# Later starts for layer 3's experts, shifted norms and sorts, and a first Silu

### What is the reference?

```python
for l in range(4):
    xn = layernorm(x)
    s = mixer[l](xn)        # 0: sine attention, 1: clustered local attention, 2: gated scan, 3: causal attention
    g = silu(ffn[l](xn))    # 0: top 2 of 8 experts, weighted; 1: one expert by a key; 2: ternary dense;
    x = x + s * g           # 3: top 2 of 8 experts, relu(x @ w1 + b1) @ w2 + b2, summed
```

### What was edited?

The first tile of layer 3's first half of experts is placed at step 14.853 in place of 14.45, that of the second half at 19.191 in place of 18.4; their ends stay at 17.9 and 22.4. Norms, sorts and combinations of several groups get other places, most by less than 0.1 step; the block of layer 0's group 5 goes from 7.2 to 7.877, behind that of group 6. Ahead of its first item ScalarE runs one Silu on one column. `-` is before, `+` is after.

```diff
-EXPERTS = [((0, 0), 2.35, 4.4), ((0, 1), 4.4, 6.6), ((1, 0), 6.9, 8.9), ((1, 1), 10.0, 12.4), ((3, 0), 14.45, 17.9),
-           ((3, 1), 18.4, 22.4)]
-DISPATCH = [(0, 0, 1.55), (0, 1, 3.3), (1, 0, 6.4), (1, 1, 9.6), (3, 0, 13.6), (3, 1, 17.65)]
-SECOND_AT = [9.2, 10.2, 11.2, 12.2, 13.2, 14.2, 15.2, 16.2]
+EXPERTS = [((0, 0), 2.35, 4.396), ((0, 1), 4.4, 6.6), ((1, 0), 6.9, 8.882), ((1, 1), 10.049, 12.4), ((3, 0), 14.853, 17.9),
+           ((3, 1), 19.191, 22.4)]
+DISPATCH = [(0, 0, 1.55), (0, 1, 3.391), (1, 0, 6.4), (1, 1, 9.6), (3, 0, 13.6), (3, 1, 17.65)]
+SECOND_AT = [9.2, 10.2, 11.2, 12.21, 13.2, 14.2, 15.2, 16.2]
...
-CHAIN = [(0.3, routed(0, 1))] + [(0.55 + 0.3 * (g - 2), joined((0, normed(0, g)), (3, routed(0, g)))) for g in range(2, 4)]
-CHAIN += [(1.75 + 0.3 * (g - 4), joined((0, normed(0, g)), (3, routed(0, g)))) for g in range(4, 8)]
-CHAIN += [(0.05, routed(0, 0)), (1.4, sorting(0, 0)), (3.15, sorting(0, 1))]
-CHAIN += [(at, layer_block(0, g)) for g, at in enumerate((4.55, 4.9, 5.25, 5.6, 6.75, 7.2, 7.65, 8.2))]
-CHAIN += [(6.3, sorting(1, 0)), (9.2, sorting(1, 1))]
+CHAIN = [(0.3, routed(0, 1))] + [(0.567 + 0.3 * (g - 2), joined((0, normed(0, g)), (3, routed(0, g)))) for g in range(2, 4)]
+CHAIN += [(1.75 + 0.226 * (g - 4), joined((0, normed(0, g)), (3, routed(0, g)))) for g in range(4, 8)]
+CHAIN += [(0.069, routed(0, 0)), (1.386, sorting(0, 0)), (3.15, sorting(0, 1))]
+CHAIN += [(at, layer_block(0, g)) for g, at in enumerate((4.55, 4.929, 5.25, 5.481, 6.75, 7.877, 7.675, 8.2))]
+CHAIN += [(6.3, sorting(1, 0)), (9.107, sorting(1, 1))]
 CHAIN += [(at, second_block(g)) for g, at in enumerate(SECOND_AT)]
-CHAIN += [(13.5, sorting(3, 0)), (17.5, sorting(3, 1))]
-CHAIN += [(at, combined(3, g)) for g, at in enumerate((18.0, 18.4, 19.2, 20.2, 22.45, 22.7, 23.2, 25.0))]
+CHAIN += [(13.464, sorting(3, 0)), (17.5, sorting(3, 1))]
+CHAIN += [(at, combined(3, g)) for g, at in enumerate((18.072, 18.4, 19.218, 20.2, 22.45, 22.7, 23.2, 25.0))]
...
             act.wait_ge(prepared, 1)
+
+            me.own(go(gam[:, 0:1], rounder[:, :], ACT.Silu))
             for item in order("ACT"):
```

More of the change, by code:

```diff
@@ L286 @@
+CHAIN += [(6.3, sorting(1, 0)), (9.107, sorting(1, 1))]
 CHAIN += [(at, second_block(g)) for g, at in enumerate(SECOND_AT)]
-CHAIN += [(13.5, sorting(3, 0)), (17.5, sorting(3, 1))]
-CHAIN += [(at, combined(3, g)) for g, at in enumerate((18.0, 18.4, 19.2, 20.2, 22.45, 22.7, 23.2, 25.0))]
-CHAIN += [(at + 0.4, [(0, ("st", 3, g, 0))]) for g, at in enumerate((18.0, 18.4, 19.2, 20.2, 22.45, 22.7, 23.2, 25.0))]
-CHAIN += [(8.6, [(0, ("gs", 2, 0, 0)), (3, ("bc", 2, 0, 0)), (6, ("quant", 2, 0, 0))])]
+CHAIN += [(13.464, sorting(3, 0)), (17.5, sorting(3, 1))]
@@ L295 @@
+CHAIN += [(at, combined(3, g)) for g, at in enumerate((18.072, 18.4, 19.218, 20.2, 22.45, 22.7, 23.2, 25.0))]
+CHAIN += [(at + 0.424, [(0, ("st", 3, g, 0))]) for g, at in enumerate((18.105, 18.4, 19.2, 20.179, 22.45, 22.77, 23.177, 25.02))]
+CHAIN += [(8.575, [(0, ("gs", 2, 0, 0)), (3, ("bc", 2, 0, 0)), (6, ("quant", 2, 0, 0))])]
 OFFSETS = {}
```

### What does the profiler show before the change?

The page is one execution under the profiler, slowest core; times in us unless marked ns, Lnnn a source line. Parts: engine busy times, 40 slices in busy tenths (PEclk is TensorE's granted clock), DMA queues, the critical chain, the costliest instruction groups (busy, mean ns, idle before and its releaser), DMA issues.

```text
span 1925.7 us, 35233 instructions
## 1 busy us (share of the span) xinstructions
PE 1597.5 (83%) x13418; PEld 1179.9 (61%) x13500; DVE 1100.0 (57%) x2653; ACT 928.7 (48%) x1454; POOL 543.7 (28%) x592
## 2 busy tenths in 40 slices
PE   4676878677766788989989897979999977999977
PEld 2343666565555566657767665657777745777754
DVE  4665764466565557656564757464645653554454
ACT  3886555454466454333545342334445433554533
POOL 0016246333345231041111101530221173331133
PEclk8556897786788788888999998879999987999977
DMA  8002344432334222021222000132323224443311
GB/s 233 8 9 71 119 128 157 125 114 86 115 105 131 84 90 74 12 78 55 92 67 86 17 2 7 37 94 84 115 95 123 99 77 132 133 139 127 104 33 39
DMA packets 112805, 168.22 MB, mean 87 GB/s; under 512 B 13824, under 2 KB 85376, under 8 KB 112512
## 3 DMA queue, kind: packets, MB, share of 16 engines
q0 software_dynamic: 34336, 125.07, 20.1%
q1 hardware_dynamic: 78304, 40.90, 7.3%
HBM read 134.47 MB, written 31.46 MB: 86 GB/s over the span
## 4 chain that ended last, share of the span: by engine, by line
PE 50%; DVE 21%; issue 11%; POOL 7%; DMA 6%; ACT 5%; SPq 1%; DVEq 0%; POOLq 0%; ACTq 0%
PE ring L864 10%; PE ring L893 7%; PE ring L1004 7%; PE py L925 6%; PE ring L1013 5%; POOL sorted_x L755 4%; DMA wbuf<-in_we,widx 3%; DVE probs L1498 3%; PE ring L838 2%; POOL ybuf L785 2%; PE ring L839 2%; ACT probs L1090 2%; PE ring L899 2%; DVE mx L1506 2%; PE ring L985 1%
## 5 line engine op out<-in xcount | busy, mean ns | idle before, releaser
L766 POOL DMA_INDIRECT wbuf<-in_we,widx x202 | 194.4, 962 | 637.1 <-DVE yo L1473 405.0
L1102 ACT ACTIVATE probs<-ring 128x1024 f32<-128x1024 f32 (+1 forms) x256 | 235.0, 918 | 263.9 <-PE ring L893 263.3
L1004 PE MATMUL ring<-xsT,wbuf 128*128 128x128 f32 x1616 | 246.0, 301 | 74.3 <-DMA wbuf<-in_we,widx 65.5
L1004 PEld LDWEIGHTS ring<-xsT,wbuf 128*128 128x128 f32 x1616 | 224.2, 213 | 95.8 <-issue 82.4
L893 PE MATMUL ring<-additive 128*128 128x256 bf16 (+2 forms) x942 | 235.4, 326 | 14.2 <-issue 14.2
L1145 ACT ACTIVATE hT<-ring,wbuf 128x128 f32<-128x128 f32 x496 | 141.4, 369 | 196.3 <-PE ring L1004 196.1
L1498 DVE SCALAR_TENSOR_TENSOR probs<-probs,ring 128x1024 f32<-128x1024 f32 x128 | 156.2, 1221 | 129.5 <-ACT probs L1090 126.6
L864 PE MATMUL ring<-qs,ks 32*128 32x256 f32 (+1 forms) x1536 | 180.1, 319 | 30.5 <-DVE probs L1498 25.5
L1013 PE MATMUL ring<-wbuf,hT 128*128 128x128 f32 x1304 | 198.5, 294 | 3.0 <-DVE hT L1460 1.3
L1013 PEld LDWEIGHTS ring<-wbuf,hT 128*128 128x128 f32 x1304 | 176.4, 204 | 34.2 <-issue 27.7
L925 PE MATMUL py<-probs,vb 128*32 128x128 f32 (+1 forms) x3072 | 194.7, 378 | 2.9 <-ACT probs L1095 2.8
(11 more groups left out here) (213 smaller groups left out, 2514.7 us busy)
## 6 DMA issues: line engine op xcount, KB each, us to landing
xsb<-sorted_x SPq DMA_DIRECT2D x52, 256.0 KB
sorted_y<-yo SPq DMA_DIRECT2D x52, 256.0 KB, 2.3
sorted_x<-vcb SPq DMA_DIRECT2D x2, 2560.0 KB, 17.7
wbuf<-in_we,widx POOLq DMA_INDIRECT x202, 4.4
sorted_x<-xn,pos POOLq DMA_INDIRECT x160, 2.2
ybuf<-sorted_y,pos POOLq DMA_INDIRECT x160
out<-x SPq DMA_DIRECT2D x8, 256.0 KB
probs<-in_sel SPq DMA_DIRECT2D x1, 1024.0 KB, 5.9
```

The costliest lines, as they stand in the source:

```text
L766: nc.gpsimd.indirect_dma_start(wbuf[:, slot, 0:n], None, t[f"we{l}"], bass.IndirectOffsetOnAxis(ap=widx[:, h, i:i + 1], axis=0)).then_inc( ...
L1004: last = mm(buf[:, 0, c * P:(c + 1) * P], wbuf[:, n % NW, c * P:(c + 1) * P], xsT[:, s_, (i % QUAD) * P:(i % QUAD + 1) * P], start=True, s ...
L1102: release(go(probs[:, (TILE_P[item] - 1) % NB, :, 0:w], buf[:, :, 0:w], ACT.Exp, scale=SM))
```

### What were the times without the change?

| what | before |
| --- | --- |
| time, median of 3 runs | 1927.37 us |
| the profiled execution: own time, span | 1927.6 us, 1925.7 us |
| TensorE matmul busy | 1597.5 us (83%) |
| VectorE busy | 1100.0 us (57%) |
| ScalarE busy | 928.7 us (48%) |
| GpSimd busy | 543.7 us (28%) |
| mean granted TensorE clock | 0.863 |
| share of TensorE in the chain that ended last | 50% |

### What was expected?

Bound, around layer 3's two expert starts, by TensorE's instruction order, with the first transpose waiting on the scatter. 1927 - 32 (idling) - 8 (clock) + 8 (attention alone) = 1895 us; 8 chances in 10 for 1876 to 1912.

### Did it help?

Run time went down by 3.2%.

The changed kernel takes 1865.72 us (median of 4 runs, 1857.15 to 1873.30) against 1928.51 us (median of 4, 1920.01 to 1929.72): 62.8 us less, a ratio of 0.9683 with a 95% interval of 0.9635 to 0.9730. The ratios in this document are estimated from the single runs and differ by about 0.001 from the quotient of two medians. The four runs of the changed kernel lie in two pairs (1857.15 and 1858.64, 1872.80 and 1873.30), and the profiled one is of the faster pair: the two profiles are 70.3 us apart, the medians 62.8.

What follows compares the result with a forecast made beforehand.

Steps and rivals of the forecast that it cites:

- the shifted places: The other moved places, outside layer 3's expert starts: small or far from where results are needed; zero, some us of noise.
- the first Silu: At the start on ScalarE: at most moves the first table load, 1.28 us, off the first copy; taken as zero.
- the later starts: Layer 3's expert starts: transposes move 0.40 and 0.79 steps, over 25 us each, so both waits should be gone.
- The holes: TensorE's waits at the two starts of layer 3's experts: removing them takes off 24 + 8.5 = 32 us of idling.
- 8 us for the clock: In and behind the holes, TensorE's half clock: estimated 8 us more gained.
- attention that runs without experts: For 1.2 steps more, TensorE busy 17.57 us of 20 against 59.81 of 60 with experts: 8 us given back.
- in stretches that TensorE fills anyway: Up to layer 3's expert ends, which stay: the work is only packed closer; no cost put on it.
- the experts outrunning their weights: Slower path at the packed experts: one more microsecond on each of 78 tiles would give 1973 us.

### Why the time fell twice as far as forecast

The forecast was 1895 us, 32 less than before; the kernel took 1865.72, 62.8 less. The direction was right, and three of its terms were wrong: the shifted places and the first Silu were taken as zero and brought 37 and 16 us, and the later starts, from which the whole 32 us were to come, brought 13.

1. "The other shifts are small, or far from where their results are needed; zero, with some us of noise." This is the step that failed most, and the main cause of the outcome. With the shifted norms, sorts, blocks and combinations alone, and neither the Silu nor layer 3's later starts, the kernel took 1889.76 us against 1926.88: 37.1 us, more than half of the whole. Three profiles have the new order of norms, sorts, blocks and combinations (these alone, with the Silu, and the changed kernel), three have the old one (the kernel before, the Silu alone, and the later starts alone). Measured from one group's projection of the queries to the next one's, the same stretches differ every time: the eighth step of layer 0 takes 90.2 to 90.8 us against 100.0 to 101.7, its fifth 82.0 to 83.2 against 90.5 to 92.5 (the next gives 6 to 10 back), layer 1's second 73.2 to 77.7 against 83.6 to 83.9, and its sixth 83.4 to 83.9 against 91.4. The last repeats to about half a microsecond in either order, which noise doesn't explain. In the first of them the trace shows what moved: the block of layer 0's group 5, about 8 us of VectorE and 8 us of GpSimd, was taken from a step that became about 10 us shorter and put into one that takes 94.1 to 94.2 us, against 90.9 in two of the profiles in the old order and 94.2 in the third. In the last, VectorE and ScalarE do the same work before and after; a shift of 0.01 step in a block of layer 2 and one of 0.036 step in the sort of layer 3's first half changed the sequence. What TensorE waited for there (old order, then new; total us, times, longest):

```profile
PE ring L864 <- DVE mx L1506: 10.5, 3, 4.3
```

```profile
PE ring L864 <- DVE mx L1506: 2.8, 1, 2.8
```

Three waits of 4.3, 3.0 and 3.2 us have become one of 2.8. Near the first, the old order has VectorE's norm (line 1247) between two of the maxima for which TensorE's next scores wait, and the new one has it behind part of the cluster work. Ahead of the third, the old order has the whole end of the sort between two maxima (timeline: start us, us, instruction, idle before):

```profile
1198.36 0.96 DVE L1506 TENSOR_REDUCE mx<-ring 128x4 f32<-128x768 f32 x1
...
1202.62 0.96 DVE L1506 TENSOR_REDUCE mx<-ring 128x4 f32<-128x768 f32 x1
...
1203.63 0.58 PE L864 MATMUL ring<-qs,kcs 32*128 32x256 f32 x2 [3.17 <-DVE mx L1506]
```

In the new order the sort is done first, and the two maxima follow at once:

```profile
1166.41 1.95 DVE L1506 TENSOR_REDUCE mx<-ring 128x4 f32<-128x768 f32 x2
```

This is read from the traces; no run changed one of these places by itself. Nor were the shifts of the other steps tried one by one. The order of the work also decides in which of seven PSUM banks each product is put: with the shifts alone 635 of 1512 products have another one, and with the later starts alone 450. Whether order or banks save the time was not tried apart.

2. That the first Silu at most moves the first table load, and is worth zero. With that one activation added and nothing else, 31 table loads became 9, each 1.283 us, ScalarE's busy time fell from 928.7 to 901.0 us and the kernel's time from 1926.88 to 1910.50: 16.4 us. Layer 0 alternates Sin with the router's Tanh, and in the kernel before each change between them loads a table. With a set loaded that has Silu, the trace runs Tanh, Sin and Silu one after the other with none between. About 28 us of loads went and only 16 us of time, 9.0 of them in layer 0's first step, where ScalarE had the least slack (busy 57.27 us of 63.80, then 41.44 of 54.80). The Trainium skill, in "ScalarE: Activation LUTs", section "Table sets: the hidden batching unit", says that tables are loaded as named sets of functions, so calls should be batched by set and not by function. By that rule the choice of the set counts and not the one load; the trace agrees, with 22 loads fewer for one more activation.

3. The holes, in which TensorE stood before the first transpose of each half of layer 3's experts, went as forecast: with the later starts alone nothing is left of these two waits, which had been 32.0 us. But the prediction added 8 us for the clock and took off 8 for attention that runs without experts, for a net of 32. The net was 13.4 us with the starts alone, 13.8 when they were taken out of the changed kernel. The mis-sized term is what is given back: some 19 us by the measured times, not 8. With the starts alone, the two steps with holes became 30.0 us shorter, and the other steps to the end 21 us longer. Of the 30.0, about 12 are work of TensorE that has gone to the other steps and not idle time saved (its busy time in the two fell from 90.5 to 86.2 and from 59.0 to 51.6 us), and no gain from the clock is to be seen on top of the 32.0. The forecast took TensorE to be busy 88% of the time without experts, from a stretch near the end, and a step of layer 3 at some 40 us, while from projection to projection they took 58 to 84 us in the kernel before. Behind the place of the second hole it is not: the changed kernel's TensorE is busy 10.51 us of 20 and 3.52 of 10, at a granted clock of 0.66 and 0.69, because VectorE, whose maxima it needs, waits there 7.76 and 6.49 us for gathered rows that stand behind scatters on GpSimd. Over the whole step it is busy 76%. And that the packed experts' work falls "in stretches that TensorE fills anyway" is true but costs: those steps were full before, so each pays for what is moved into it, 63.9 us in place of 58.6. Moving work from a half-filled stretch into full ones saves only the idle time that nothing else then fills.

The path on which it could have been slower, the experts outrunning their weights, did not open: the total wait for the weights was 73.0 us after and 65.5 before, and 62.4 with the later starts alone.

The three parts multiply: 0.9815 x 0.9923 x 0.9942 = 0.9683, the ratio measured for all together. The gain is thus 37 us of placement, 16 us of table set and 13 us of later starts (by the intervals 27 to 44, 8 to 21 and 6 to 16; the three medians add to 67 for a measured 62.8, a difference within these).

### What carries over to other kernels?

Count the table loads before costing an added activation: its value is the set that it leaves loaded for what follows. When engines run in one planned order, look at how full the engines of a block are in its old and in its new step (here VectorE 65.77 us of 101.10 and 56.97 of 94.20; that this is the reason of the gain was not tried by a run of its own), and read a small shift as a change of sequence, not of time. When a wait is taken away by moving work behind it, subtract what that work costs where it lands and look for the waits that the old one hid.

### What did the runs show of the hardware?

- One set of ScalarE's tables serves Silu, Sin and Tanh: after the one load ahead of Silu the changed kernel ran its first 300 us, with all three in them, without another load; the kernel before had 23 in that time. A load took 1.283 us, in every group of the profile.
- The time of a stretch repeats closely where its order is the same. One stretch took 91.4 us in three profiles of kernels with one order and 83.4 to 83.9 us in three with another, while whole runs of the changed kernel lie 16 us apart (1857.15 to 1873.30).
- In the step whose second hole was removed by the later starts alone TensorE's granted clock did not recover: it was 0.78 with the hole and 0.71 without it. TensorE was idle 25.1 us of 84.1 with the hole, 23.8 of them in one wait, and 13.9 of 65.5 without it, the longest wait then being 9.39 us.
